# A third buffer pair for cell one-hots, and a new order of the work around it, in a graph layer of a GNN kernel

## The chip, the core and the metric

One core of a Trainium2 chip runs the whole program in one launch. The metric is the device time of one execution in microseconds (us); the time before is the median of three runs.

## What is computed

The input is 6250 nodes with 256 features each and 206250 directed edges (100000 pairs in both directions and one loop per node). The reference, cut to what matters here:

```
h   = layernorm(x)
z   = relu(conv(h, W1, b1));  z = conv(z, W2, b2)
x   = x + z / norm(z)                 # per row
x   = x + moe_ffn(layernorm(x))       # 8 experts, top 2
conv(z, W, b) = segment_sum((z @ W)[src] * dis[src] * dis[dst], dst) + b     # dis = 1/sqrt(degree)
```

## The kernel before

Nodes are taken in blocks of 128, NB = 49 blocks. A convolution is done as a product with a matrix of edge counts: for each pair (destination block d, source block s) there is a *cell*, a 128x128 count matrix. The first convolution builds all 49x49 cells, uses each at once, and stores them to HBM; the second convolution fetches them again. The change concerns the first convolution, where four engines work in one loop over d (23 turns of a loop with two blocks in it, and blocks 0, 47 and 48 written out).

For each block d, the work is in these steps. Three blocks are in flight at a time: d is aggregated, the slots of d+1 are filled, and the edges of d+2 are ranked.

- **Prefix (block d+2).** VectorE (DVE) makes `marks`, a one-hot of each edge in a window of 36 columns over its source block, and `pairs`. TensorE (PE) counts ranks in six chunks, `prefix(b, c)`, c = 0 to 5, all in one PSUM buffer; after each, ScalarE (ACT) empties it with `keep_prefix(b, c)` (L821), and the next chunk waits for that.
- **Rank (block d+2).** DVE waits for all six chunks and runs `hit` (L1572), `halve`, `window_sum` (L1583), `rank` and `keep_ranks`. `codes` and `marks` of block d+3 stand between them.
- **Slots (block d+1).** DVE makes three groups of `slot_hots` (L1601) from the ranks, and two `values` (L1566, the two halves of `values_buf`). PE multiplies them in `to_slots(b, j)`, j = 0 to 2 (L1106). ACT keeps the sum with `keep_slots` (L829, L830).
- **Cells (block d).** DVE makes cell one-hots in four units (`cell_hots(d, par, u, a)`, L1614; u is the unit, a is 0 for sources and 1 for destinations). A unit serves two batches of 7 cells, the last one a single batch. PE builds a batch with 7 matmuls in `build(r, d, q)` (L1118), q = 0 to 6; ACT copies it to SBUF with `take_cells` (L859); PE uses it in `aggregate` (L1136, 14 matmuls of 128x256).
- **Product (block d-1).** DVE adds the sums with `take_sums` (L1624), ACT scales them (`scale_agg`, L865), PE turns them (`turn_agg`, L1145), ACT does `cut_agg` (L872), PE multiplies by W2 (`agg_times`, L1153), ACT stores the product with `keep_product` (L880, L881), DVE makes its low half with `low2` (L1634).

Every engine has its own program, in the order written by hand; engines wait for each other only on semaphores. On PE that order is `rounds(d)`: for each q, `build` of batch q+1 (or of batch 0 of the next block), then `to_slots` (q = 1 to 3), `aggregate(q)`, and one or two chunks of the prefix. On DVE it is `block_hots(d)`, on ACT `block_cells(d)`.

The cell one-hots have two buffer pairs, and a unit u lies in pair u % 2. So unit 0 of block d+1 goes where unit 2 of block d lies, and waits until PE has built batch 5 of block d:

```
if not (first and u < 2):
    gate(dve, cells_counted, BATCHES * d + (2 * u if u >= 2 else u + 1))
```

`cells_counted` starts at 2 and rises by one with each batch. `src_t` (edge sources) and `dst_f` (edge destinations as float) are 1616 columns each in SBUF. They are read at the start and, for edges that found no slot, in a branch at the end (`if_left`); no instruction of that branch stands in this execution's trace.

Of the kernel before, what the change touches and what calls it, by code (L numbers as in the profile page):

```python
# [43 lines left out]
NBLK = 50  # L44
# [64 lines left out]
def build(nc, x, src, dst, dst_spans, W1, b1, W2, b2, router, w1, w3, w2, out):  # L109
    with ExitStack() as ctx:  # L110
# [26 lines left out]
        def graph_buf(n, dt=F32):  # L137
# [34 lines left out]

        cell_hot = [[shared[:, (2 * r + q) * hot_cols:(2 * r + q + 1) * hot_cols].bitcast(BF16).rearrange("p (g n t) -> p g n t", g=CELLS, t=2)
                     for q in range(2)] for r in range(2)]
        slot_hot = [shared[:, 4 * hot_cols + j * third_cols:4 * hot_cols + (j + 1) * third_cols].bitcast(BF16).rearrange("p (g n t) -> p g n t", g=THIRD // 2, t=2)
# [187 lines left out]
        def ps_cell(r, c):  # L363
            return ps[:, 2 * r + c // 4, (c % 4) * P:(c % 4 + 1) * P]
# [181 lines left out]
        def _(sp):  # L546
# [44 lines left out]
            with if_left(sp, left_regs):  # L591
                for r in range(2):
                    sp.wait_ge(rest_stored[r], 16 * (rests(r) + 1))
                sp.dma_start(gr_i[0:GP, :], dst_spans).then_inc(left_moved, 16)
                sp.wait_ge(left_phase, 1)
                sp.dma_start(bounds_dram.rearrange("(p q) c -> p (q c)", q=GQ), gbo[0:GP, :]).then_inc(left_moved, 16)
                sp.wait_ge(left_moved, 32)
                sp.dma_start(bounds, bounds_dram.rearrange("(a g) c -> a (g c)", a=1)).then_inc(left_moved, 16)
                sp.wait_ge(parts_made, NBLK)
                store_u(0)  # L600
                with sp.Fori(0, NB, 1) as b:
                    sp.wait_ge(rest_made, b + (NB + 1))
                    sp.dma_start(rest_rows(b), rest_now[0]).then_inc(rest_stored[0], 16)
                sp.wait_ge(parts2_made, 2 + 2 * NB)
                store_u(1)
                sp.wait_ge(rest_stored[0], 16 * (NB + rests(0) + 1))
                for r in range(2):
                    sp.wait_ge(u_stored[r], 16 * NBLK)
                sp.dma_start(left_sums[:, 0:NB], rest_dram[0:NB * P, :].rearrange("(b p) d -> p b d", p=P)).then_inc(left_moved, 16)
                sp.wait_ge(left_phase, 4)  # L610
                sp.dma_start(rest_dram[0:NB * P, :].rearrange("(b p) d -> p b d", p=P), left_sums[:, 0:NB]).then_inc(left_moved, 16)
                sp.wait_ge(left_moved, 80)

# [139 lines left out]
        def _(act):  # L753
# [129 lines left out]
            def block_cells(d, dr, stores, bucket=True, slots_of_next=True, first=False, last=False):  # L883


                for q in range(BATCHES):
                    if q + 1 < BATCHES:
                        take_cells(d, q + 1, (dr + q + 1) % 2, first)
                    elif not last:
                        take_cells(d + 1, 0, 1 - dr, False)  # L890
                    if q == 0 and not first:
                        scale_agg(d - 1)
                    if q == 2 and not first:
                        cut_agg(d - 1, 1 - dr)
                    if q == 4 and not first:
                        keep_product(d - 1, 1 - dr, stores)
                    if q == 3 and slots_of_next:
                        keep_slots(d + 1, 1 - dr, first)
                    if bucket and q < 5:
                        for c in ((0,), (1,), (2,), (3, 4), (5,))[q]:  # L900
                            keep_prefix(d + 2, c)
# [11 lines left out]
            with if_left(act, left_regs):  # L913
                def stage_ids(layer):
                    with act.Fori(0, ROUNDS, 1) as k:
                        for r in range(SLOTS):

                            gate(act, slot_free[r], k + (layer * ROUNDS + 1))
                            nc.scalar.copy(idx_ring[:, r, :], src_t[:, bass.ds((k * SLOTS + r) * JT, JT)]).then_inc(idx_staged[r], 1)

                stage_ids(0)
                act.wait_ge(left_phase, 3)
# [81 lines left out]
        def _(pe):  # L1004
# [105 lines left out]
            def build(r, d, q):  # L1110

                pe.wait_ge(cell_hots_made, UNITS * d + (q // 2 + 1))

                n = BATCHES * d + q
                pe.wait_ge(cells_ready, n + 1)
                for c in range(CELLS):
                    at = (q % 2) * CELLS + c
                    mm = nc.tensor.matmul(ps_cell(r, c), cell_hot[q // 2 % 2][0][:, at // 2, :, at % 2], cell_hot[q // 2 % 2][1][:, at // 2, :, at % 2],  # L1118
                                          start=True, stop=True, skip_group_check=True)
                mm.then_inc(cells_counted, 1)  # L1120
# [35 lines left out]
            def rounds(d, dr, bucket=True, slots_of_next=True, first=False, last=False):  # L1156


                for q in range(BATCHES):
# [4 lines left out]
                    if slots_of_next and 1 <= q <= 3:  # L1164
                        to_slots(d + 1, q - 1)
                    if bucket and q == 3:
                        prefix(d + 2, 3)
                    if first:
                        pe.wait_ge(parts_made, (q + 1) * CELLS)
                    aggregate(q, BATCHES * d + q, d, dr)  # L1170
                    if q == 1 and not first:
                        turn_agg(d - 1, 1 - dr)
                    if q == 3 and not first:
                        agg_times(d - 1, 1 - dr)
                    if bucket and q < 5:
                        prefix(d + 2, (0, 1, 2, 4, 5)[q])

# [66 lines left out]
            with if_left(pe, left_regs):  # L1244
                pe.wait_ge(left_moved, 48)
                pe.wait_ge(left_phase, 2)
# [141 lines left out]
        def _(dve):  # L1388
# [42 lines left out]
            dve.wait_ge(edges_loaded, 16)  # L1431
            v.tensor_copy(dst_f, dst_i)
            v.tensor_scalar(lo_i, dst_i, LO - 1, None, ALU.bitwise_and)
# [170 lines left out]
            def cell_hots(d, par, u, a, first=False):  # L1604
# [3 lines left out]
                if a == 0:  # L1608
                    if u == 0:
                        gate(dve, slots_kept, d + 1)  # L1610
                    if not (first and u < 2):
                        gate(dve, cells_counted, BATCHES * d + (2 * u if u >= 2 else u + 1))
                at = slots[:, par, a, u * UNIT:u * UNIT + cells_of].rearrange("p (g t) -> p g t", t=2)
                ins = v.tensor_tensor(cell_hot[u % 2][a][:, 0:cells_of // 2],  # L1614
                                      at.unsqueeze(2).to_broadcast([P, cells_of // 2, P, 2]),
# [39 lines left out]
            def block_hots(d, dr, bucket=True, slots_of_next=True, first=False, last=False):  # L1655
# [18 lines left out]
                if bucket:  # L1674
                    window, coming = load_windows(d + 2, 2)
                    ends(d + 2, window)
                    values(d + 2, 0)
                if not last:
                    cell_hots(d + 1, 1 - dr, 0, 0)
                if bucket:  # L1680
                    values(d + 2, 1)
                if not last:
                    cell_hots(d + 1, 1 - dr, 0, 1)
                if not first:
                    low2(d - 1, 1 - dr)
                if bucket:
                    hit(d + 2)
                    codes(d + 3, coming)
                    halve(d + 2)
                if not last:  # L1690
                    cell_hots(d + 1, 1 - dr, 1, 0)
                if bucket:
                    window_sum(d + 2)
                    marks(d + 3)
                    rank(d + 2, window)
                    keep_ranks(d + 2, window)
# [112 lines left out]
            with if_left(dve, left_regs):  # L1809
# [3 lines left out]

                dve.wait_ge(left_moved, 16)
                gr = gr_i[0:GP, :].rearrange("p (q e) -> p q e", q=GQ)
                v.tensor_reduce(gbi[0:GP, 0:GQ], gr, AX, ALU.min)
                left_then(1, v.tensor_reduce(gbi[0:GP, GQ:2 * GQ], gr, AX, ALU.max))
                left_then(2, v.tensor_scalar(gbi[0:GP, :], gbi[0:GP, :], 7, None, ALU.logical_shift_right))
                pair = gbo[0:GP, :].rearrange("p (q c) -> p q c", c=2)
                v.tensor_copy(pair[:, :, 0], gbi[0:GP, 0:GQ])  # L1820
                v.tensor_copy(pair[:, :, 1], gbi[0:GP, GQ:2 * GQ]).then_inc(left_phase, 1)
                with dve.Fori(0, NBLK, 1) as b:
                    one = bass.ds(b, 1)
                    v.tensor_tensor(acc_block(b), parts[:, 0, one, :].rearrange("p a d -> p (a d)"), parts[:, 1, one, :].rearrange("p a d -> p (a d)"), ALU.add).then_inc(left_step, 1)
                dve.wait_ge(left_step, 2 + NBLK)
                v.memset(tick[:, 0:1], 0.0).then_inc(left_phase, 1)
                dve.wait_ge(left_moved, 48)
                add_left(0)
                v.memset(tick[:, 0:1], 0.0).then_inc(left_phase, 1)
                with dve.Fori(0, NB, 1) as b:  # L1830
                    gate(dve, high2_made, b + (NB + 1))
                    v.scalar_tensor_tensor(half2(1, b), psM[0], scale2[:, bass.ds(b, 1)], half2(0, b), ALU.mult, ALU.subtract).then_inc(parts2_made, 1)
                left_then(3 + NBLK, v.tensor_scalar(dst_f, dst_f, 1.0, None, ALU.add))
                left_then(4 + NBLK, v.tensor_tensor(dst_f, dst_f, code, ALU.mult))
                left_then(5 + NBLK, v.tensor_scalar(dst_f, dst_f, -1.0, None, ALU.add))
                dve.wait_ge(left_moved, 64)
                add_left(1)
                v.memset(tick[:, 0:1], 0.0).then_inc(left_phase, 1)
                dve.wait_ge(left_moved, 80)
            v.memset(tick[:, 0:1], 0.0).then_inc(graph_over, 1)  # L1840
# [287 lines left out]
```

## Time and profile before

| | us |
|---|---|
| median of 3 runs (lowest, highest) | 2969.51 (2966.12, 2970.64) |
| the profiled execution, its own time | 2964.16 |
| its span in the trace | 2961.9 |
| busy in the span: PE, DVE, ACT | 2681.4, 1631.9, 961.7 |

The busy times are means over stages that differ: counting of degrees (up to some 220 us), preparation (to 300), the loop of the first convolution (300 to 1400), the second convolution (to 2080), the expert layer (to the end). Times in the rows below are microseconds from the start of the span. In a timeline, one row can stand for a run of like instructions, and the bracket at its end is the idle time of the engine before it and what ended it.

### The profile page before, as it was taken

What the parts mean: (1) busy time and instruction counts of PE and PEld (TensorE: products, weight loads), DVE (VectorE), ACT (ScalarE), POOL (GpSimd) and SP (SyncE); (2) the same over time, 40 slices, a digit from 0 to 9 for tenths busy, and PEclk for the clock granted to TensorE, in tenths of its full rate; (3) what the DMA queues carried; (4) which work ended last, traced back from release to release, by engine and by line L of the source; (5) the groups of instructions that cost most, each with busy time, mean ns of one, the idle gap of its engine ahead of it and who ended that gap; (6) DMA issues with size and microseconds to landing.
All of it is one profiled execution on the core that took longest, in us unless ns stands there. A gap on an engine that the chain in (4) does not pass through costs nothing.

```text
span 2961.9 us, 68329 instructions
## 1 busy us (share of the span) xinstructions
PE 2681.4 (91%) x21969; PEld 2171.5 (73%) x21970; DVE 1631.9 (55%) x3515; ACT 961.7 (32%) x1869; POOL 262.5 (9%) x210
## 2 busy tenths in 40 slices
PE   3976999999999999999899999994999999999998
PEld 2874777777777777777798898884677777777776
DVE  9987777777777777777223323334233333333333
ACT  1545445455455444544211111111222222222221
POOL 0000000000000000000002012213111111111112
PEclk9996999999999999999999999997999999999999
DMA  3000111111112121111477677665122212211211
GB/s 118 0 0 26 72 73 72 72 71 73 73 70 75 73 74 73 70 73 71 142 207 215 185 233 216 206 198 188 27 32 32 32 32 32 32 31 32 32 31 25
DMA packets 188126, 251.15 MB, mean 85 GB/s; under 512 B 25235, under 2 KB 184194, under 8 KB 187574
## 3 DMA queue, kind: packets, MB, share of 16 engines
q1 hardware_dynamic: 160096, 216.84, 23.1%
q0 software_dynamic: 20352, 26.26, 5.1%
q10 hardware_dynamic: 7596, 6.94, 0.7%
q8 instruction: 55, 0.90, 0.1%
q14 instruction: 27, 0.22, 0.0%
HBM read 131.14 MB, written 119.46 MB: 85 GB/s over the span
## 4 chain that ended last, share of the span: by engine, by line
PE 71%; DVE 13%; issue 9%; DVEq 2%; ACT 2%; DMA 1%; SPq 0%; POOL 0%; POOLq 0%; ACTq 0%
PE ps L1136 27%; PE ps L1322 17%; PE ps L1339 10%; PE ps L1106 3%; PE ps L1118 3%; PE ps L1331 2%; PE ps L1096 2%; DVE late L1583 2%; DVE late L1572 2%; DVE late L1601 2%; PE ps L1090 2%; PE ps L1153 1%; PE ps L1078 1%; ACT tiles L821 1%; DVE w L1483 1%
## 5 line engine op out<-in xcount | busy, mean ns | idle before, releaser
L1136 PE MATMUL ps<-w 128*128 128x256 f16 x4802 | 601.6, 279 | 9.4 <-issue 9.4
L1136 PE MATMUL ps<-acc,w 128*128 128x256 f16 x4802 | 546.9, 275 | 21.3 <-DMA w<-cells 21.3
L1136 PEld LDWEIGHTS ps<-acc,w 128*128 128x128 f16 x4802 | 473.1, 99 | 79.3 <-DMA w<-cells 16.4
L1136 PEld LDWEIGHTS ps<-w 128*128 128x128 f16 x4802 | 464.2, 100 | 74.8 <-issue 16.7
L1322 PE MATMUL ps<-w,tiles 128*128 x1696 | 507.3, 452 | 2.9 <-DVE hid L2025 2.2
L1614 DVE TENSOR_TENSOR late<-late,w 128x1792 bf16<-128x1792 bf16 (+1 forms) x392 | 381.9, 986 | 183.2 <-PE ps L1118 175.8
L1322 PEld LDWEIGHTS ps<-w,tiles 128*128 128x128 f32 x1696 | 321.8, 190 | 155.9 <-issue 5.1
L859 ACT CAST w<-ps 128x896 f16<-128x896 f32 x343 | 309.7, 903 | 127.0 <-PE ps L1118 117.7
L821 ACT ACTIVATE tiles<-ps 128x392 bf16<-128x392 f32 x294 | 185.2, 630 | 328.4 <-PE ps L1096 328.3
L734 POOL DMA_INDIRECT expert_lists<-late,pos_i x98 | 96.9, 989 | 1969.0 <-DVE pos_i L1966 1941.2
L2025 DVE TENSOR_TENSOR hid<-hid,ps 128x684 f32<-128x684 f32 x106 | 91.9, 867 | 311.6 <-PE ps L1331 294.2
L742 POOL DMA_INDIRECT out_rows<-tiles,token_i x106 | 165.1, 1557 | 725.3 <-issue 718.9
L1118 PE MATMUL ps<-late 128*128 128x128 bf16 x2401 | 200.8, 222 | 26.7 <-DVE late L1614 26.7
L2032 DVE COPY hid<-ps 114x768 f32<-114x768 f32 x106 | 101.5, 958 | 213.5 <-PE ps L1339 213.5
L1875 DVE TENSOR_TENSOR late<-w,ps 128x256 f32<-128x256 f32 x49 | 20.6, 421 | 338.5 <-PE ps L1136 338.5
L1118 PEld LDWEIGHTS ps<-late 128*128 128x128 bf16 x2401 | 149.7, 98 | 71.4 <-DVE late L1614 37.7
L1339 PE MATMUL ps<-acc,hid 114*128 x636 | 162.9, 392 | 3.5 <-DVE tiles L2054 3.5
L1566 DVE TENSOR_TENSOR hid<-w,late 128x1800 bf16<-128x1800 bf16 x98 | 107.0, 1093 | 97.5 <-PE ps L1106 96.8
L986 ACT ACTIVATE hid<-ps 128x684 f32<-128x684 f32 x106 | 78.6, 741 | 251.0 <-PE ps L1322 250.4
L1339 PE MATMUL ps<-late,hid 114*128 x636 | 154.8, 379 | 0.0
L1106 PE MATMUL ps<-hid,late 128*128 128x100 bf16 x1764 | 119.1, 221 | 35.1 <-DVE late L1601 35.1
L986 ACT ACT_TABLE_LOAD x52 | 66.7, 1283 | 243.1 <-PE ps L1322 243.1
(254 smaller groups left out, 3065.8 us busy)
## 6 DMA issues: line engine op xcount, KB each, us to landing
cells<-w SPq DMA_DIRECT2D x343, 224.0 KB, 1.9
w<-cells SPq DMA_DIRECT2D x343, 224.0 KB, 3.3
tiles<-expert_lists SPq DMA_DIRECT2D x106, 130.0 KB, 2.0
w<-rest_rows SPq DMA_DIRECT2D x49, 128.0 KB, 2.1
acc<-in_x SPq DMA_DIRECT2D x1, 6144.0 KB
late<-in_x SPq DMA_DIRECT2D x48, 128.0 KB, 2.1
out_rows<-late ACTq DMA_DIRECT2D x48, 128.0 KB, 3.1
w<-in_w SPq DMA_DIRECT2D x23, 237.0 KB, 3.1
```

The source lines that it names most:

```text
L742: pool.indirect_dma_start(out=out, out_offset=bass.IndirectOffsetOnAxis(ap=token_i[:, r:r + 1], axis=0), in_=yb[:, r, 0:D], in_offset=None ...
L821: nc.scalar.activation(near[:, c, :, 0:NB].rearrange("p g s t -> p g t s"), psPrefix.rearrange("p (g t) s -> p g t s", t=2), ACT.Relu).the ...
L859: nc.scalar.copy(cells[q].rearrange("p t n -> p (t n)"), ps[:, 2 * r:2 * r + 2, :].rearrange("p a n -> p (a n)")[:, 0:CELLS * P]).then_inc ...
L986: nc.scalar.activation(s1.rearrange("p (c n) -> p c n", c=2), ps[:, 0:2, 0:HH], ACT.Silu).then_inc(silu_made, 1)
L1106: mm = nc.tensor.matmul(psSlot, slot_hot[j][:, t // 2, :, t % 2], values_buf[:, :, n // 2, :, n % 2], start=n == 0, stop=n == WIN - 1, ski ...
L1118: mm = nc.tensor.matmul(ps_cell(r, c), cell_hot[q // 2 % 2][0][:, at // 2, :, at % 2], cell_hot[q // 2 % 2][1][:, at // 2, :, at % 2], sta ...
L1136: mm = nc.tensor.matmul(psSum[dr], cells[q][:, c], of[:, part, q * CELLS + c], start=q == 0 and c == 0 and part == 0, stop=q == BATCHES - ...
L1322: mm = nc.tensor.matmul(ps[:, 2 * a + c, 0:HH], xT[:, r, k], w13[:, a, k, bass.ds(e * HP + c * HH, HH)], start=k == 0, stop=k == KC - 1)
L1339: mm = nc.tensor.matmul(ps[:, 6, 0:D], hT[0:HC, c, :], w2_rows(c)[:, bass.ds(e * D, D)], start=c == 0, stop=c == NHC - 1)
L1566: v.tensor_tensor(values_buf[:, q], marks_buf, in_pairs(window_ends[:, q], SC), ALU.mult)
L1614: ins = v.tensor_tensor(cell_hot[u % 2][a][:, 0:cells_of // 2], at.unsqueeze(2).to_broadcast([P, cells_of // 2, P, 2]), pair_numbers.unsqu ...
L2032: v.tensor_copy(hT[0:HC].rearrange("p (a c) n -> p a (c n)", a=2), ps[0:HC, 4:6, 0:3 * P]).then_inc(hT_ready, 1)
```

## The change

It has three parts. A third pair of buffers for cell one-hots is laid over `src_t` and `dst_f`; units 0, 1, 2, 3 now go to pairs 0, 1, 2, 1, and the counts that a unit waits for follow from that. The copy that filled `dst_f` at the start is gone, and the branch for left edges loads both arrays again. On DVE both `values` stand together ahead of unit 0 of the next block, and `window_sum` and `marks` ahead of the first half of unit 1. The chunks of a block's prefix stand in four steps instead of five: PE runs chunks 2 and 3 in step q = 2 and chunks 4 and 5 in step q = 3, with `agg_times` in step 2 and `keep_product` (ACT) in step 3, each one step earlier than before.

```diff
+        cell_hot.append([cell_pairs(of[:, 0:hot_cols]) for of in (src_t.bitcast(F32), dst_f)])
+        HOT = (0, 1, 2, 1)
+        CELLS_BY = (4 - BATCHES, 2, 8 - BATCHES, 6)
...
# SP, in the branch for left edges
+                sp.dma_start(src_t, src).then_inc(left_moved, 16)
+                sp.dma_start(dst_f.bitcast(I32), dst).then_inc(left_moved, 16)
...
# ACT, block_cells
-                    if q == 4 and not first:
-                        keep_product(d - 1, 1 - dr, stores)
                     if q == 3 and slots_of_next:
                         keep_slots(d + 1, 1 - dr, first)
-                    if bucket and q < 5:
-                        for c in ((0,), (1,), (2,), (3, 4), (5,))[q]:
+                    if q == 3 and not first:
+                        keep_product(d - 1, 1 - dr, stores)
+                    if bucket and q < 4:
+                        for c in ((0,), (1,), (2, 3), (4, 5))[q]:
                             keep_prefix(d + 2, c)
...
# PE, rounds
-                    if bucket and q == 3:
-                        prefix(d + 2, 3)
+                    if bucket and q in (2, 3):
+                        prefix(d + 2, 2 * q - 2)
                     aggregate(q, BATCHES * d + q, d, dr)
-                    if q == 3 and not first:
+                    if q == 2 and not first:
                         agg_times(d - 1, 1 - dr)
-                    if bucket and q < 5:
-                        prefix(d + 2, (0, 1, 2, 4, 5)[q])
+                    if bucket and q < 4:
+                        prefix(d + 2, (0, 1, 3, 5)[q])
...
# DVE, at the start
-            v.tensor_copy(dst_f, dst_i)
...
# DVE, cell_hots
-                    if not (first and u < 2):
-                        gate(dve, cells_counted, BATCHES * d + (2 * u if u >= 2 else u + 1))
+                    if not (first and u < 3):
+                        gate(dve, cells_counted, BATCHES * d + CELLS_BY[u])
...
# DVE, block_hots
                     values(d + 2, 0)
+                    values(d + 2, 1)
                 if not last:
                     cell_hots(d + 1, 1 - dr, 0, 0)
-                if bucket:
-                    values(d + 2, 1)
-                if not last:
                     cell_hots(d + 1, 1 - dr, 0, 1)
                 if not first:
                     low2(d - 1, 1 - dr)
                     hit(d + 2)
                     codes(d + 3, coming)
                     halve(d + 2)
+                    window_sum(d + 2)
+                    marks(d + 3)
                 if not last:
                     cell_hots(d + 1, 1 - dr, 1, 0)
                 if bucket:
-                    window_sum(d + 2)
-                    marks(d + 3)
                     rank(d + 2, window)
                     keep_ranks(d + 2, window)
```

## Rows read from the trace of the kernel before

**Rows 1.** The page: GB/s that the DMA engines moved, 40 slices of 74 us.

```profile
GB/s 118 0 0 26 72 73 72 72 71 73 73 70 75 73 74 73 70 73 71 142 207 215 185 233 216 206 198 188 27 32 32 32 32 32 32 31 32 32 31 25
```

**Rows 2.** Waits inside the loop: total us, times, longest us.

```profile
DVE late L1614 <- PE ps L1118: 162.5, 64, 3.2
...
DVE hid L1566 <- PE ps L1106: 94.4, 46, 2.4
...
PE ps L1106 <- DVE late L1601: 34.3, 46, 0.9
PE ps L1118 <- DVE late L1614: 25.1, 46, 2.0
PE ps L1078 <- DVE w L1548: 24.4, 45, 0.6
```

**Rows 3.** Timeline of PE: start us, us. `to_slots(d+1, 0)` of several blocks, one aggregate.

```profile
299.85 0.76 PE L1106 MATMUL ps<-hid,late 128*128 128x100 bf16 x12 [0.87 <-DVE late L1601]
...
707.09 1.18 PE L1106 MATMUL ps<-hid,late 128*128 128x100 bf16 x12 [0.74 <-DVE late L1601]
708.08 2.85 PE L1136 MATMUL ps<-w 128*128 128x256 f16 x14
...
732.21 0.77 PE L1106 MATMUL ps<-hid,late 128*128 128x100 bf16 x12 [0.74 <-DVE late L1601]
...
755.36 0.76 PE L1106 MATMUL ps<-hid,late 128*128 128x100 bf16 x12 [0.74 <-DVE late L1601]
...
1400.24 1.18 PE L1106 MATMUL ps<-hid,late 128*128 128x100 bf16 x12 [0.75 <-DVE late L1601]
```

**Rows 4.** Timeline of PE inside one block: `to_slots` j = 2, chunk 3, aggregate, agg_times, chunk 4.

```profile
739.03 0.74 PE L1106 MATMUL ps<-hid,late 128*128 128x100 bf16 x12
739.61 0.30 PE L1078 MATMUL ps<-w,less_upper 128*128 128x294 bf16 x1
...
740.37 1.70 PE L1136 MATMUL ps<-w 128*128 128x256 f16 x14
741.91 1.03 PE L1153 MATMUL ps<-late,tiles 128*128 128x256 f32 x4
742.77 0.30 PE L1078 MATMUL ps<-w,less_upper 128*128 128x294 bf16 x1
```

**Rows 5.** Timeline of DVE, two blocks of the loop.

```profile
721.70 1.09 DVE L1566 TENSOR_TENSOR hid<-w,late 128x1800 bf16<-128x1800 bf16 x1
...
737.93 0.18 DVE L1557 COPY late<-w 128x72 bf16 x1
739.92 1.09 DVE L1566 TENSOR_TENSOR hid<-w,late 128x1800 bf16<-128x1800 bf16 x1 [1.82 <-PE ps L1106]
744.26 1.09 DVE L1614 TENSOR_TENSOR late<-late,w 128x1792 bf16<-128x1792 bf16 x1 [3.24 <-PE ps L1118]
745.27 1.09 DVE L1566 TENSOR_TENSOR hid<-w,late 128x1800 bf16<-128x1800 bf16 x1
...
747.67 1.09 DVE L1572 TENSOR_TENSOR late<-tiles,w 128x1800 bf16<-128x1800 bf16 x1
...
748.91 0.63 DVE L1578 TENSOR_TENSOR late<-late 128x900 bf16<-128x900 bf16 x1
```

**Rows 6.** Timeline of ACT in the same block: chunk 3 kept, `keep_product`, chunk 5 kept.

```profile
740.56 0.63 ACT L821 ACTIVATE tiles<-ps 128x392 bf16<-128x392 f32 x1
...
745.19 0.48 ACT L880 ACTIVATE tiles<-ps,rest_scale 128x256 f32<-128x256 f32 x1
...
746.34 0.64 ACT L821 ACTIVATE tiles<-ps 128x392 bf16<-128x392 f32 x1 [0.30 <-PE ps L1096]
```

**Rows 7.** Windows: us, busy by engine, granted TensorE clock, DMA share, GB/s.

```profile
705.00:710.00 5.00, 3.96 (x32) 2.85 (x31) 5.00 (x8) 1.77 (x3) 0.00 (x0) 0.70 0.17 64
710.00:715.00 5.00, 5.00 (x53) 3.96 (x51) 3.08 (x6) 2.07 (x4) 0.00 (x0) 0.96 0.08 30
```

**Rows 8.** Timeline of DVE at the start: the copy to `dst_f`.

```profile
5.55 1.00 DVE L1432 CAST late<-w 128x1616 f32<-128x1616 int32 x1
```

More of the change, by code:

```diff
@@ L170, in build, with cell_pairs @@
         rows = shared[:, 0:SLOTS * JT * D].bitcast(F16).rearrange("p (s j d) -> p s j d", s=SLOTS, j=JT)
-        cell_hot = [[shared[:, (2 * r + q) * hot_cols:(2 * r + q + 1) * hot_cols].bitcast(BF16).rearrange("p (g n t) -> p g n t", g=CELLS, t=2)
-                     for q in range(2)] for r in range(2)]
+        def cell_pairs(flat):
+            return flat.bitcast(BF16).rearrange("p (g n t) -> p g n t", g=CELLS, t=2)
+        cell_hot = [[cell_pairs(shared[:, (2 * r + q) * hot_cols:(2 * r + q + 1) * hot_cols]) for q in range(2)] for r in range(2)]
+        cell_hot.append([cell_pairs(of[:, 0:hot_cols]) for of in (src_t.bitcast(F32), dst_f)])
+        HOT = (0, 1, 2, 1)
+        CELLS_BY = (4 - BATCHES, 2, 8 - BATCHES, 6)
         slot_hot = [shared[:, 4 * hot_cols + j * third_cols:4 * hot_cols + (j + 1) * third_cols].bitcast(BF16).rearrange("p (g n t) -> p g n t", g=THIRD // 2, t=2)
@@ L594, in _ @@
                 sp.dma_start(gr_i[0:GP, :], dst_spans).then_inc(left_moved, 16)
+                sp.wait_ge(left_moved, 16)
+                sp.dma_start(src_t, src).then_inc(left_moved, 16)
+                sp.wait_ge(left_moved, 32)
+                sp.dma_start(dst_f.bitcast(I32), dst).then_inc(left_moved, 16)
                 sp.wait_ge(left_phase, 1)
                 sp.dma_start(bounds_dram.rearrange("(p q) c -> p (q c)", q=GQ), gbo[0:GP, :]).then_inc(left_moved, 16)
-                sp.wait_ge(left_moved, 32)
+                sp.wait_ge(left_moved, 64)
                 sp.dma_start(bounds, bounds_dram.rearrange("(a g) c -> a (g c)", a=1)).then_inc(left_moved, 16)
@@ L611, in _ @@
                 sp.dma_start(rest_dram[0:NB * P, :].rearrange("(b p) d -> p b d", p=P), left_sums[:, 0:NB]).then_inc(left_moved, 16)
-                sp.wait_ge(left_moved, 80)
+                sp.wait_ge(left_moved, 112)
             def fetch_cells(d, q):
@@ L919, in stage_ids @@
                             nc.scalar.copy(idx_ring[:, r, :], src_t[:, bass.ds((k * SLOTS + r) * JT, JT)]).then_inc(idx_staged[r], 1)
+                act.wait_ge(left_moved, 48)
                 stage_ids(0)
@@ L1117, in build @@
                     at = (q % 2) * CELLS + c
-                    mm = nc.tensor.matmul(ps_cell(r, c), cell_hot[q // 2 % 2][0][:, at // 2, :, at % 2], cell_hot[q // 2 % 2][1][:, at // 2, :, at % 2],
+                    mm = nc.tensor.matmul(ps_cell(r, c), cell_hot[HOT[q // 2]][0][:, at // 2, :, at % 2], cell_hot[HOT[q // 2]][1][:, at // 2, :, at % 2],
                                           start=True, stop=True, skip_group_check=True)
@@ L1244, in _ @@
             with if_left(pe, left_regs):
-                pe.wait_ge(left_moved, 48)
+                pe.wait_ge(left_moved, 80)
                 pe.wait_ge(left_phase, 2)
@@ L1610, in cell_hots @@
                         gate(dve, slots_kept, d + 1)
-                    if not (first and u < 2):
-                        gate(dve, cells_counted, BATCHES * d + (2 * u if u >= 2 else u + 1))
+                    if not (first and u < 3):
+                        gate(dve, cells_counted, BATCHES * d + CELLS_BY[u])
                 at = slots[:, par, a, u * UNIT:u * UNIT + cells_of].rearrange("p (g t) -> p g t", t=2)
-                ins = v.tensor_tensor(cell_hot[u % 2][a][:, 0:cells_of // 2],
+                ins = v.tensor_tensor(cell_hot[HOT[u]][a][:, 0:cells_of // 2],
                                       at.unsqueeze(2).to_broadcast([P, cells_of // 2, P, 2]),
@@ L1812, in left_then @@
                     dve.wait_ge(left_step, n)
-                dve.wait_ge(left_moved, 16)
+                dve.wait_ge(left_moved, 48)
+                left_then(1, v.tensor_copy(dst_f, dst_f.bitcast(I32)))
                 gr = gr_i[0:GP, :].rearrange("p (q e) -> p q e", q=GQ)
                 v.tensor_reduce(gbi[0:GP, 0:GQ], gr, AX, ALU.min)
-                left_then(1, v.tensor_reduce(gbi[0:GP, GQ:2 * GQ], gr, AX, ALU.max))
-                left_then(2, v.tensor_scalar(gbi[0:GP, :], gbi[0:GP, :], 7, None, ALU.logical_shift_right))
+                left_then(2, v.tensor_reduce(gbi[0:GP, GQ:2 * GQ], gr, AX, ALU.max))
+                left_then(3, v.tensor_scalar(gbi[0:GP, :], gbi[0:GP, :], 7, None, ALU.logical_shift_right))
                 pair = gbo[0:GP, :].rearrange("p (q c) -> p q c", c=2)
@@ L1824, in _ @@
                     v.tensor_tensor(acc_block(b), parts[:, 0, one, :].rearrange("p a d -> p (a d)"), parts[:, 1, one, :].rearrange("p a d -> p (a d)"), ALU.add).then_inc(left_step, 1)
-                dve.wait_ge(left_step, 2 + NBLK)
+                dve.wait_ge(left_step, 3 + NBLK)
                 v.memset(tick[:, 0:1], 0.0).then_inc(left_phase, 1)
-                dve.wait_ge(left_moved, 48)
+                dve.wait_ge(left_moved, 80)
                 add_left(0)
@@ L1832, in _ @@
                     v.scalar_tensor_tensor(half2(1, b), psM[0], scale2[:, bass.ds(b, 1)], half2(0, b), ALU.mult, ALU.subtract).then_inc(parts2_made, 1)
[L1833 to L1836, printed above, removed]
+                left_then(4 + NBLK, v.tensor_scalar(dst_f, dst_f, 1.0, None, ALU.add))
+                left_then(5 + NBLK, v.tensor_tensor(dst_f, dst_f, code, ALU.mult))
+                left_then(6 + NBLK, v.tensor_scalar(dst_f, dst_f, -1.0, None, ALU.add))
+                dve.wait_ge(left_moved, 96)
                 add_left(1)
                 v.memset(tick[:, 0:1], 0.0).then_inc(left_phase, 1)
-                dve.wait_ge(left_moved, 80)
+                dve.wait_ge(left_moved, 112)
             v.memset(tick[:, 0:1], 0.0).then_inc(graph_over, 1)
```

## The prediction

> **What bounds the kernel now.** I read the page's slices first: up to about 1400 us the DMA engines move some 72 GB/s, in the second convolution three times that [rows 1], so transfers do not bind the loop. Then the waits inside the loop. PE is the engine with the most work, yet it waits in every block, 46 times each, for three things that DVE makes: slot one-hots (34.3 us), cell one-hots (25.1) and marks (24.4), together 83.8 us or 1.82 us a block. DVE in turn waits for PE: 162.5 us before cell one-hots (PE had not built the batch whose buffer they take) and 94.4 us before `values` (PE had not used the slots) [rows 2]. Neither is full; they wait for each other in turn.
>
> The pace is the distance between two starts of `to_slots(d+1, 0)`. From 299.85 to 1400.24 us there are 46 blocks, 23.92 us each. A block at full clock takes 23.15 us (732.21 to 755.36), but the one from 707.09 to 732.21 took 25.12 [rows 3]. The difference is the clock: after the waits, the granted clock was 0.70 over 705 to 710 us [rows 7], a mix of the two levels 1.2 and 2.4 GHz, and an aggregate took 2.85 us there against 1.70 [rows 3, 4].
>
> The closed chain of one block follows from the timelines. On DVE the first half of unit 0 of the next block starts only at 744.26 after 3.24 us of idling for batch 5. Behind it, with no gap, come the second `values`, the second half of unit 0, `low2` and then `hit` at 747.67. ACT keeps chunk 5 of the prefix, for which `hit` also waits, from 746.34 to 746.98 [rows 5, 6]. So two things end nearly together: the buffer of unit 0, and 0.7 us before it the last chunk. From the second `values` (745.27) all is one run of DVE work to the slot one-hots that release PE at 755.36: 10.09 us. In the block that ends with the loop's jump it is 10.51 (721.70 to 732.21), so the jump costs DVE 0.42 [rows 3, 5].
>
> **The change, part by part.**
>
> *Third buffer pair.* Unit 0 no longer waits for batch 5, as its pair was last read by batches 0 and 1. The 3.24 us go. What is late next on DVE is the first `values`: its buffer is free only when PE ran `to_slots` j = 2 of the block before it. DVE reaches it at about 738.1, PE lets it go at 739.92, 0.89 us after that `to_slots` started [rows 4, 5]. This wait stays. Units 1 and 3 still share a pair; unit 1 waits for batch 6, which PE builds three microseconds or more before DVE comes to it in the new order, so I cost it at nothing.
>
> *Order on DVE.* No instruction of the block is added or dropped. `window_sum` now stands right behind `halve`, whose result it needs; before, an unrelated instruction lay between. `halve` takes 0.63 us [rows 5]; I add 0.2 for a wait that overlap hid before (bounds 0.0 and 0.5).
>
> *Four steps of the prefix.* On PE, chunk 3 and `agg_times` now stand ahead of `to_slots` j = 2 instead of behind it: 0.76 us (739.61 to 740.37) and 0.86 (741.91 to 742.77) [rows 4]. That lengthens the way from j = 0 to j = 2 from 6.82 us (732.21 to 739.03) to 8.44 [rows 3, 4]. This is a cost, as the `values` wait for j = 2. Its return is an earlier chunk 5. ACT is free after `keep_slots` 1.53 us behind the start of j = 2 (740.56 minus 739.03), runs `keep_product` in at most 0.96 (two of 0.48) and keeps chunk 4 in 0.63, so until 3.12 [rows 4, 6]. PE would want chunk 5 at 0.58 + 0.76 + 1.54 = 2.88 (j = 2, chunk 4, an aggregate) [rows 4], so it waits some 0.3 us there. Chunk 5 is then kept by about 3.2 + 0.76 + 0.2 + 0.64 = 4.8 us behind j = 2.
>
> *The new closed chain.* DVE starts the first `values` 0.89 behind j = 2, then needs 1.01 for each of the two `values` and the two halves of unit 0 and 0.39 for `low2`, and reaches `hit` at 5.3. That is later than 4.8, so DVE and not the prefix sets the pace, and `keep_product` and the 0.3 us on PE are covered; without those 0.5 us of cover, each further delay of ACT would count in full. The sum for a block:
>
> - PE, from j = 0 to j = 2: 8.44
> - until the first `values`: 0.89
> - DVE from there to the next j = 0: the old run of 10.09, with the first `values` and the first half of unit 0 now in it (two of 1.01), and 0.2: 12.31
>
> together 21.64, and 22.06 in the block with the jump; the mean is 21.85. Before, it was 23.15 and 23.57, mean 23.36, at full clock, and 23.92 with the clock's losses [rows 3, 5].
>
> Does PE arrive in time? A block at full clock held 23.36 minus 1.82 of waiting, 21.54 us of PE work, and a little less, since a waiting engine's last matmul is shown as busy to its end. With the 0.3 us it arrives about when DVE does. Marks are ready some 2 us before PE asks, unit 1 some 0.3. So PE's waits shrink from three of 1.82 us to about 0.3 to 0.6, and I take it that the clock then stays at its upper level. Gain of the loop: 46 x (23.92 - 21.85) = 95 us.
>
> By the Trainium skill, page "Perfetto Trace Analysis", section Optimization Strategy, a gap that repeats on the engine that should be saturated can mean too few buffers. Read that way the added pair would end the gaps and PE's own work would set the pace; the time would be that of rival 2 below. The 94.4 us before `values`, a buffer that the change does not double, speak against that.
>
> *The rest.* The copy to `dst_f` takes 1.00 us [rows 8] in a run of DVE work that everything waits for: -0.9. The blocks written out ahead of the loop and behind it change alike; I give them one block's gain, -2. The writes of unit 2 at another address might be slower; they lie ahead of the first `values`, where DVE would be idle for 0.89 + 8.44 minus its other work, over 3 us, so even twice the 1.09 us for both halves is hidden; ahead of another wait it would cost 2.2. Stores of cells go from 72 to 79 GB/s, far below what the second convolution moves [rows 1]. SP gets no new DMA in the loop; its store of the product waits behind the store of batch 5 as before. The two loads and further waits stand in a branch that is not taken.
>
> Sum: 2964.16 - 95 - 0.9 - 2 = 2866 on the scale of the profiled execution. The median of the three runs is 5.35 us above that execution; on that scale 2871.
>
> **The rivals.**
>
> 1. *The clock still falls.* The closed chain is as computed, but PE's remaining wait of up to 0.66 us behind each jump is enough for it. Then the difference of 23.92 and 23.36 stays: 46 x 0.56 = 26 us back, 2897. For it: a fall came after waits of 0.54 to 0.74 us each, on the mean, three in a row [rows 2, 3]. Against it: what is left is one such wait. The Trainium skill, page "TensorE: Matmul & The Clock Gate", Part 1, says that the clock rests at its lower level and activity lifts it; the rows agree with that order of events (0.70, then 0.96 after the waits) [rows 7], but not on how small a wait is harmless.
> 2. *PE becomes the bound.* If DVE loses less than I add, PE's work sets the pace at about 21.4: 46 x 2.5 + 3 = 118 us, 2851.
> 3. *Only the buffer helps.* ACT keeps the chunks no earlier than now; `hit` then gains only the 0.6 us between 746.98 with its wake-up and 747.67: 46 x 0.6 = 28, 2942. Against it stands the cover of 0.5 us above.
> 4. *Slower.* One mechanism: ACT is the new wait. `cut_agg`, `keep_slots` and `keep_product` now stand in front of `keep_prefix` in the steps with two chunks, and PE, which runs in order, cannot go on to `to_slots` without the kept chunk. If PE waited out `keep_product` (0.96), a `keep_prefix` (0.63) and a `take_cells` of about 0.9, 2.5 us a block, the block would take 24.35 and the time 2989. It decides from 2.07 us a block on. Against it: between chunks 2 and 3 PE has an aggregate and `agg_times`, 2.4 us, to cover ACT; and between a chunk and the next with only a build and a `to_slots` in between, PE showed no wait before (no idle time at 739.61) [rows 4].
> 5. *No change.* A further wait that the trace hides takes DVE's place.
>
> **Chances and range.** Forecast 0.64, rival 1 0.14, rival 2 0.09, rival 3 0.05, rival 4 0.05, rival 5 0.03. A measurement of this kernel tells some 0.2% (6 us) from no change. Faster are the first four, 0.92; the same 0.03; slower 0.05. The forecast's own range is 2859 to 2889: 0.3 us a block either way for the added 0.2 and the wake-up times. The range for 8 in 10 is 2843 to 2905: it takes in the forecast, rival 1 and most of rival 2.
>
> **What would show it.** In the loop: the distance of two j = 0 starts 21.6 and 22.1 in turn; DVE's wait for PE before cell one-hots (L1614) near zero, and its wait before `values` (L1566) up from 2.1 us a block to about 3; PE's waits for marks and for cell one-hots gone and one for slot one-hots left, under 0.7 us; `hit` with no wait of its own; the granted clock at 1.00 in the loop. I am wrong if PE waits for ACT's kept chunks by more than 0.5 us a block, if `hit` waits for the prefix, or if aggregates of 2.8 us still occur.

## The result and the profile after

The changed kernel takes 2866.34 us, the median of 4 runs (2865.4 to 2869.43), against 2967.82 for the kernel before on the same chip (4 runs, 2962.52 to 2970.64): a ratio of 0.966, 95% interval 0.9645 to 0.9679, or 101.5 us less. Forecast were 2871 us and a range of 2843 to 2905.

The profiled execution took 2869.43 us with a span of 2867.2. `to_slots` is now on line 1116. Its rows with a bracket are the starts of `to_slots(d+1, 0)` and answer to [rows 3]; the one at 720.30 is j = 2, and behind it stand chunk 4 of the prefix, the aggregate and chunk 5 of the same block, as in [rows 4] (timeline of PE):

```profile
296.06 0.76 PE L1116 MATMUL ps<-hid,late 128*128 128x100 bf16 x12 [0.88 <-DVE late L1610]
...
711.85 0.77 PE L1116 MATMUL ps<-hid,late 128*128 128x100 bf16 x12 [0.30 <-DVE late L1610]
...
720.30 0.75 PE L1116 MATMUL ps<-hid,late 128*128 128x100 bf16 x12
720.89 0.30 PE L1088 MATMUL ps<-w,less_upper 128*128 128x294 bf16 x1
...
721.64 1.70 PE L1146 MATMUL ps<-w 128*128 128x256 f16 x14
723.18 0.31 PE L1088 MATMUL ps<-w,less_upper 128*128 128x294 bf16 x1
...
733.96 0.77 PE L1116 MATMUL ps<-hid,late 128*128 128x100 bf16 x12 [0.75 <-DVE late L1610]
...
755.64 0.76 PE L1116 MATMUL ps<-hid,late 128*128 128x100 bf16 x12 [0.29 <-DVE late L1610]
...
1302.78 0.77 PE L1116 MATMUL ps<-hid,late 128*128 128x100 bf16 x12 [0.74 <-DVE late L1610]
```

Two kinds of block alternate, 22.11 us (711.85 to 733.96) and 21.68 (to 755.64). No long ones are left among them. From 296.06 to 1302.78 the 46 blocks take 1006.72 us, 21.89 each, where they took 23.92 [rows 3]: 93.7 us less. The way from j = 0 to j = 2 is 8.45 us (711.85 to 720.30).

The waits inside the loop (total us, times, longest), to be read against [rows 2]:

```profile
DVE hid L1575 <- PE ps L1116: 158.5, 46, 3.5
...
PE ps L1116 <- DVE late L1610: 24.7, 47, 0.9
...
DVE late L1623 <- issue: 7.2, 22, 0.4
...
PE ps L1128 <- DVE late L1623: 0.5, 1, 0.5
```

DVE's 162.5 us of waiting for a batch to be built are gone. What is left ahead of cell one-hots (L1623) is 7.2 us of the loop's jump. The wait before `values` rose from 94.4 to 158.5 us. PE waits for slot one-hots alone, apart from 0.5 us once: 0.54 us a block on the mean instead of 1.82, and by the rows above some 0.75 in a block with the jump and 0.30 in one without.

One block on DVE, as [rows 5] (timeline of DVE): the last instruction ahead of the wait, the two `values`, `hit`, `halve`, `window_sum`, and the second half of unit 1 behind the jump:

```profile
717.58 0.17 DVE L1566 COPY late<-w 128x72 bf16 x1
721.20 2.10 DVE L1575 TENSOR_TENSOR hid<-w,late 128x1800 bf16<-128x1800 bf16 x2 [3.45 <-PE ps L1116]
...
725.62 1.08 DVE L1581 TENSOR_TENSOR late<-tiles,w 128x1800 bf16<-128x1800 bf16 x1
...
726.86 0.63 DVE L1587 TENSOR_TENSOR late<-late 128x900 bf16<-128x900 bf16 x1
727.63 1.09 DVE L1592 TENSOR_REDUCE late<-late 128x36 f32<-128x900 bf16 x1
...
731.48 1.09 DVE L1623 TENSOR_TENSOR late<-late,w 128x1792 bf16<-128x1792 bf16 x1 [0.33 <-issue]
```

From `values` at 721.20 DVE does not stop until the jump, and `hit` has no wait of its own. On ACT (timeline, as [rows 6]) `keep_product` is followed by chunk 4, and chunk 5 is kept until 724.69, 0.93 us before `hit`:

```profile
721.77 0.47 ACT L889 ACTIVATE hid<-ps,rest_scale 128x256 f32<-128x256 f32 x1
722.14 0.47 ACT L890 ACTIVATE acc<-ps,scale 128x256 f32 x1
722.50 0.63 ACT L830 ACTIVATE tiles<-ps 128x392 bf16<-128x392 f32 x1
724.06 0.63 ACT L830 ACTIVATE tiles<-ps 128x392 bf16<-128x392 f32 x1 [0.93 <-PE ps L1106]
```

The windows around the wait, as [rows 7], and the whole loop (us, busy by engine, clock, DMA share, GB/s): the granted clock is 1.00 throughout, and cells are stored at 79 GB/s.

```profile
295.50:1305.00 1009.50, 984.64 (x10415) 804.98 (x10416) 830.37 (x1200) 538.26 (x922) 0.00 (x0) 1.00 0.22 79
705.00:710.00 5.00, 5.00 (x54) 4.56 (x53) 4.71 (x9) 2.72 (x3) 0.00 (x0) 1.00 0.45 164
710.00:715.00 5.00, 4.70 (x52) 3.54 (x50) 5.00 (x8) 1.77 (x3) 0.00 (x0) 1.00 0.25 92
```

Outside the loop: it begins 3.8 us earlier (296.06 against 299.85), and from its last j = 0 to the second convolution it is 38.9 us instead of 41.9. From there to the end the same code took 1519.7 us before and 1525.5 here. A second profile of the changed kernel has 296.80, 40.9 and 1516.1 in these three places. So a profile of one execution moves by 2 us in the second place and by 9 in the third on its own, and differences of that size belong to no edit.

### The profile page after: what moved, and what is told of

Its sections match the earlier page's. It is cut to its first block, busy times and chain, and to the rows that moved or that the text cites. A ratio compares the mean times of both kernels' runs of the same rounds, so it can differ in the third digit from the quotient of the medians.

```text
span 2867.2 us, 68328 instructions
## 1 busy us (share of the span) xinstructions
PE 2646.8 (92%) x21969; PEld 2155.5 (75%) x21970; DVE 1628.8 (57%) x3514; ACT 954.5 (33%) x1869; POOL 262.3 (9%) x210
## 4 chain that ended last, share of the span: by engine, by line
PE 65%; DVE 19%; issue 11%; DVEq 2%; DMA 1%; ACT 1%; SPq 1%; POOLq 0%; ACTq 0%
PE ps L1146 23%; PE ps L1332 17%; PE ps L1349 10%; DVE late L1623 5%; PE ps L1116 3%; PE ps L1341 2%; DVE hid L1575 2%; PE ps L1128 2%; DVE late L1581 2%; DVE late L1610 2%; PE ps L1163 1%; PE ps L1106 1%; DVE w L1492 1%; DVE late L1587 1%; PE ps L1100 1%
## 5 line engine op out<-in xcount | busy, mean ns | idle before, releaser
L1146 PE MATMUL ps<-w 128*128 128x256 f16 x4802 | 581.9, 273 | 9.5 <-issue 9.5
L1146 PEld LDWEIGHTS ps<-w 128*128 128x128 f16 x4802 | 451.3, 98 | 73.6 <-issue 22.3
L1623 DVE TENSOR_TENSOR late<-late,w 128x1792 bf16<-128x1792 bf16 (+1 forms) x392 | 377.1, 984 | 15.3 <-issue 7.2
L2040 DVE COPY hid<-ps 114x768 f32<-114x768 f32 x106 | 101.5, 957 | 213.5 <-PE ps L1349 213.5
L1610 DVE TENSOR_TENSOR late<-late,w 128x1536 bf16<-128x1536 bf16 x147 | 135.6, 950 | 0.2
```

What stands on the lines that cost most here:

```text
L1146: mm = nc.tensor.matmul(psSum[dr], cells[q][:, c], of[:, part, q * CELLS + c], start=q == 0 and c == 0 and part == 0, stop=q == BATCHES - ...
L1610: v.tensor_tensor(slot_hot[j], in_pairs(window_ranks[:, j * THIRD:(j + 1) * THIRD], P), number_pairs(THIRD // 2, P), ALU.is_equal).then_in ...
L1623: ins = v.tensor_tensor(cell_hot[HOT[u]][a][:, 0:cells_of // 2], at.unsqueeze(2).to_broadcast([P, cells_of // 2, P, 2]), pair_numbers.unsq ...
L2040: v.tensor_copy(hT[0:HC].rearrange("p (a c) n -> p a (c n)", a=2), ps[0:HC, 4:6, 0:3 * P]).then_inc(hT_ready, 1)
```

## The experiments

The theory is the closed chain of the prediction: PE from j = 0 to j = 2, then DVE from `values` to the next slot one-hots. The rivals are that too few buffers were the cause (then PE binds once they are there), that the late prefix was the cause, and that PE or ACT sets the pace by now. Each time is compared with the kernel before that ran on the same chip in the same session. The changed kernel ran again beside the first three:

> The changed kernel once more, beside the other three on the same chip, as what they are compared with. Every theory: 2866 within 4 us.

Measured: 2863.26 us, 0.9664 of before (0.9647 to 0.9681). Its loop took 1006.80 us from the first j = 0 to the last.

**The buffer alone.** The changed kernel with the orders on DVE, PE and ACT as before:

```diff
                     values(d + 2, 0)
+                if not last:
+                    cell_hots(d + 1, 1 - dr, 0, 0)
+                if bucket:
                     values(d + 2, 1)
                 if not last:
-                    cell_hots(d + 1, 1 - dr, 0, 0)
                     cell_hots(d + 1, 1 - dr, 0, 1)
...
-                        for c in ((0,), (1,), (2, 3), (4, 5))[q]:
+                        for c in ((0,), (1,), (2,), (3, 4), (5,))[q]:
...
# agg_times, keep_product, window_sum and PE's chunks likewise back in their old steps
```

> The third buffer pair alone (with the copy to dst_f gone); the orders on VectorE, TensorE and ScalarE as before. Closed-chain theory: values, unit 0 and the other half run through early, but low2 waits for the product as it is kept now and hit waits for chunk 5, so hit starts only some 0.56 us earlier in a block: distance of two j = 0 starts 22.6 and 23.0 us instead of 23.15 and 23.57, and since TensorE still waits some 1.3 us a block, between none and all of the 0.56 us a block that the clock costs stays. Time 2915 to 2940. Rival (too few buffers were the cause): TensorE becomes the bound with this alone, 2850 to 2870.

Measured: 2934.44 us, 0.989 (0.987 to 0.9909), 31 us less. Timelines of PE and of DVE, one block:

```profile
534.31 0.76 PE L1116 MATMUL ps<-hid,late 128*128 128x100 bf16 x12 [0.74 <-DVE late L1610]
...
556.91 0.76 PE L1116 MATMUL ps<-hid,late 128*128 128x100 bf16 x12 [0.74 <-DVE late L1610]
...
579.93 0.77 PE L1116 MATMUL ps<-hid,late 128*128 128x100 bf16 x12 [0.74 <-DVE late L1610]
```

```profile
548.43 0.48 DVE L1643 SCALAR_TENSOR_TENSOR acc<-ps,scale,acc 128x256 f32 x1 [2.29 <-ACT acc L890]
549.22 1.10 DVE L1581 TENSOR_TENSOR late<-tiles,w 128x1800 bf16<-128x1800 bf16 x1 [0.31 <-ACT tiles L830]
```

The blocks at full clock take 22.60 and 23.02 us; others take some 24.2, and the mean of 46 is 23.34, so the clock still costs 0.5 us a block. DVE's wait for the batch became a wait of 2.29 us in `low2` for the product and 0.31 in `hit` for chunk 5: those were next in line. The rival of too few buffers, which had 2850 to 2870, falls.

**The order alone.** The kernel before with the new order on PE and ACT:

```diff
-                        for c in ((0,), (1,), (2,), (3, 4), (5,))[q]:
+                        for c in ((0,), (1,), (2, 3), (4, 5))[q]:
...
-                    if q == 3 and not first:
+                    if q == 2 and not first:
                         agg_times(d - 1, 1 - dr)
...
# keep_product in step 3; two buffer pairs and DVE's order as before
```

> The four steps of the prefix alone (TensorE and ScalarE order of the changed kernel), two buffer pairs and the VectorE order as before. Closed-chain theory: batch 5 is built some 0.7 us later behind j = 0, unit 0 waits for that batch, and all behind it moves by as much: distance 23.85 and 24.25, with the clock's losses some 24.6, so slower than before by 20 to 35 us: 2988 to 3003. Rival (the late prefix was the cause): faster than before by 20 us or more, since chunk 5 is kept 1.8 us earlier.

Measured: 3013.42 us, 1.0166 (1.0146 to 1.0187), so 48 us slower. Timelines of PE and of DVE:

```profile
622.65 0.76 PE L1106 MATMUL ps<-hid,late 128*128 128x100 bf16 x12 [0.74 <-DVE late L1601]
646.91 0.76 PE L1106 MATMUL ps<-hid,late 128*128 128x100 bf16 x12 [0.74 <-DVE late L1601]
672.47 1.18 PE L1106 MATMUL ps<-hid,late 128*128 128x100 bf16 x12 [0.69 <-DVE late L1601]
```

```profile
635.40 1.09 DVE L1614 TENSOR_TENSOR late<-late,w 128x1792 bf16<-128x1792 bf16 x1 [2.31 <-PE ps L1118]
```

A block with the jump at full clock takes 24.26 us (622.65 to 646.91), as the chain says; the one behind it 25.56, with a granted clock of 0.76 over its first microseconds (645 to 650). Unit 0 still waits for batch 5, which PE now builds later. The mean of 45 blocks is 24.96, of which 24.08 is the chain; the clock took 0.88 a block, more than the 0.56 that I had carried over from before. That is what the expectation missed, and why the time lies 10 us above its range of 2988 to 3003. The rival of the late prefix falls: alone, the earlier prefix is a loss.

**`window_sum` one place later.** One step back, towards the old order:

```diff
                     halve(d + 2)
-                    window_sum(d + 2)
-                    marks(d + 3)
                 if not last:
                     cell_hots(d + 1, 1 - dr, 1, 0)
                 if bucket:
+                    window_sum(d + 2)
+                    marks(d + 3)
```

> The changed kernel with one step back: the first half of unit 1 stands again between halve and window_sum, so that window_sum has no wait for halve. Closed-chain theory: the 0.2 us of that wait go in every block, distance 21.45 and 21.87, time 9 us less than the changed kernel: 2857. Rival (TensorE is the bound by now): no difference, 2866.

Measured: 2856.34 us, 0.9627 (0.9611 to 0.9643), 7 us under the changed kernel beside it. Two blocks take 43.31 us (timeline of PE) against 43.79, 0.24 a block:

```profile
688.88 0.76 PE L1116 MATMUL ps<-hid,late 128*128 128x100 bf16 x12 [0.56 <-DVE late L1610]
...
710.33 0.76 PE L1116 MATMUL ps<-hid,late 128*128 128x100 bf16 x12
...
732.19 0.76 PE L1116 MATMUL ps<-hid,late 128*128 128x100 bf16 x12 [0.55 <-DVE late L1610]
```

On DVE the step behind `halve` is 0.54 us here, where the changed kernel has 0.77 (726.86 to 727.63):

```profile
703.89 0.63 DVE L1587 TENSOR_TENSOR late<-late 128x900 bf16<-128x900 bf16 x1
704.43 1.09 DVE L1623 TENSOR_TENSOR late<-late,w 128x1792 bf16<-128x1792 bf16 x1
```

So a quarter of a microsecond on DVE is worth a quarter on PE, and the order of these two was a small loss in the change. Over the whole loop that is 10.9 us in the two profiles (1006.80 to 995.92), of which the time shows 7.

**A spare product in the idle time and in the chain.** The changed kernel with one more instruction of 1.0 us on DVE, once ahead of the first `values` and once behind the second:

```diff
                     ends(d + 2, window)
+                    v.tensor_tensor(hits, marks_buf, marks_buf, ALU.mult).then_inc(spare_made, 1)    # one kernel
                     values(d + 2, 0)
                     values(d + 2, 1)
+                    v.tensor_tensor(hits, marks_buf, marks_buf, ALU.mult).then_inc(spare_made, 1)    # the other
...
+                    gate(dve, spare_made, d + 1)
                     hit(d + 2)
```

> The changed kernel with one spare product of 128x1800 on VectorE in every block (about 1.0 us, its result is never used), put ahead of the first values, where VectorE waits some 3.4 us for j = 2. Closed-chain theory: hidden, the time stays at 2864 within 4 us. Rival (VectorE has too much work altogether): 1.0 us in each of 47 blocks, 2911.

> The same spare product behind the second values, so inside the run that the closed chain counts. Closed-chain theory: every block 1.0 us longer, distances 22.7 and 23.1, 47 us more: 2911, and up to 26 us on top if the longer wait of TensorE lets the clock fall again. Rival (TensorE or the prefix sets the pace): less than half of that, under 2887.

Measured: 2865.02 us ahead of `values` (0.9664, 0.965 to 0.9679), no different from the changed kernel; 2939.62 behind them (0.9921, 0.9906 to 0.9936), 75 us more. In the first, DVE's wait before `values` shrank by the length of the instruction, from 3.45 to 2.44 us (107.5 us over 44). The second, in a timeline of PE:

```profile
699.57 0.77 PE L1117 MATMUL ps<-hid,late 128*128 128x100 bf16 x12 [0.75 <-DVE late L1611]
...
722.75 0.80 PE L1117 MATMUL ps<-hid,late 128*128 128x100 bf16 x12 [0.74 <-DVE late L1611]
...
747.11 0.76 PE L1117 MATMUL ps<-hid,late 128*128 128x100 bf16 x12 [0.74 <-DVE late L1611]
```

The blocks are 22.68 and 23.19 us where the clock holds (here 23.18), a full microsecond more, and some are 24.36: the waits of PE have grown to 1.5 us a block (31.2 and 30.5 us over 41 blocks) and the clock falls again (0.83 over 720 to 725 us). In the profile the loop is 72 us longer than that of the changed kernel: by the blocks at full clock 48 of them are the instruction, and the other 24 are the clock. One instruction of the same length costs nothing or 75 us by where it stands, and DVE's total work says neither.

**The third `to_slots` earlier.** If the chain is the bound, shortening the way to j = 2 must bring PE to its own limit. On top of the later `window_sum`:

```diff
-                    if slots_of_next and 1 <= q <= 3:
+                    if slots_of_next and 1 <= q <= 2:
                         to_slots(d + 1, q - 1)
...
                     aggregate(q, BATCHES * d + q, d, dr)
...
-                    if q == 2 and not first:
-                        agg_times(d - 1, 1 - dr)
+                    if slots_of_next and q == 2:
+                        to_slots(d + 1, 2)
                     if bucket and q < 4:
                         prefix(d + 2, (0, 1, 3, 5)[q])
+                    if q == 2 and not first:
+                        agg_times(d - 1, 1 - dr)
```

> The changed kernel with window_sum as in the run that put it later, and on TensorE the third to_slots pulled from step 3 into step 2, right behind the aggregate, with chunk 3 and agg_times behind it. Nothing else moves. Closed-chain theory: the way from j = 0 to j = 2 shrinks by 2.04 us (a build, a chunk, agg_times), the chain falls under TensorE's own work of 21.25 us a block, and TensorE becomes the bound: distances near 21.3, 26 us less than the changed kernel, 2838. Rival (hit would then wait for chunk 5, which does not move): the chain ends at 20.9 and 21.3 by that way as well, so nothing is lost; if ScalarE's order holds chunk 4 or the slots back by over a microsecond, no gain over 2857.

Measured: 2860.18 us, 0.9651 (0.9638 to 0.9664): 3 to 4 of the 26 us, and no gain at all over the kernel with the later `window_sum` that it builds on (2856.34). The way from j = 0 to j = 2 is 6.40 us (713.53 to 719.93) instead of 8.45, as intended, and PE's waits for slot one-hots are gone. But every block takes 21.81 us, against a mean of 21.66 there, as a new wait took their place, ahead of chunk 5 (timeline of PE):

```profile
713.53 0.75 PE L1116 MATMUL ps<-hid,late 128*128 128x100 bf16 x12
...
719.93 0.76 PE L1116 MATMUL ps<-hid,late 128*128 128x100 bf16 x12
...
725.51 0.31 PE L1088 MATMUL ps<-w,less_upper 128*128 128x294 bf16 x1 [0.40 <-ACT tiles L830]
...
735.34 0.75 PE L1116 MATMUL ps<-hid,late 128*128 128x100 bf16 x12
```

ACT keeps chunk 4 only behind `keep_slots` and `keep_product`. That is the case that the expectation named, though it needed 0.4 us and not over a microsecond, since PE had nothing to spare. DVE, too, waits 1.6 us a block there, ahead of unit 0 for `keep_slots` (71.2 us over 44), but PE waits for nothing that DVE makes. The next kernel differs in ACT's order alone, which moves both forward:

```diff
-                    if q == 3 and slots_of_next:
-                        keep_slots(d + 1, 1 - dr, first)
-                    if q == 3 and not first:
-                        keep_product(d - 1, 1 - dr, stores)
-                    if bucket and q < 4:
-                        for c in ((0,), (1,), (2, 3), (4, 5))[q]:
+                    if bucket and q < 3:
+                        for c in ((0,), (1,), (2, 3))[q]:
                             keep_prefix(d + 2, c)
+                    if q == 2 and slots_of_next:
+                        keep_slots(d + 1, 1 - dr, first)
+                    if bucket and q == 3:
+                        keep_prefix(d + 2, 4)
+                    if q == 3 and not first:
+                        keep_product(d - 1, 1 - dr, stores)
+                    if bucket and q == 3:
+                        keep_prefix(d + 2, 5)
```

> The order with the third to_slots in step 2, and on ScalarE keep_slots at the end of step 2 and keep_product behind chunk 4 instead of ahead of it. In the run before, TensorE was busy without a stop except for 0.40 us a block ahead of chunk 5, for which ScalarE had to keep chunk 4 behind keep_product. If that wait is what ate the gain: it goes, VectorE's chain stays under TensorE's work, distances near 21.35, some 20 us less than that run: 2840. Rival (TensorE has as much work in this order whatever it waits for): 2856 to 2860 as before.

Measured: 2835.22 us, 0.9563 (0.9546 to 0.958), the fastest of all: 126 us under the kernel before, where the change was 102 under its own, and 5 us below the 2840 that were expected. PE has no wait left (timeline of PE, then the window of the loop):

```profile
701.01 0.75 PE L1120 MATMUL ps<-hid,late 128*128 128x100 bf16 x12
...
722.25 0.75 PE L1120 MATMUL ps<-hid,late 128*128 128x100 bf16 x12
...
743.48 0.75 PE L1120 MATMUL ps<-hid,late 128*128 128x100 bf16 x12
```

```profile
320.00:1280.00 960.00, 959.45 (x10220) 797.27 (x10218) 817.47 (x1175) 529.73 (x904) 0.00 (x0) 1.00 0.22 82
```

Every block takes 21.24 us, with the jump or without it. That is PE's own work: it is busy for 959.45 of the 960 us, so there is no wait left in the loop for an order to remove.

## Why the prediction held, and where its steps were off

- *The closed chain.* Forecast 21.64 and 22.06 us a block, measured 21.68 and 22.11. Its terms: 8.44 from j = 0 to j = 2, measured 8.45; 0.89 until `values`, measured 0.90 (720.30 to 721.20); `values` to the next j = 0 with the jump 12.73, measured 12.76 (721.20 to 733.96). The loop gained 93.7 us where 95 were forecast. The runs with one part alone show why the buffer and the four steps of the prefix had to be counted together: -31 and +48 us apart, -102 in one kernel. Of the third part, the order on DVE, only `window_sum` was run by itself, and it was a small loss; the two `values` side by side were not tried alone, and the chain counts the same work for them in either order. One reading was loose: the block of 25.12 us ends with the jump, so of its 1.97 us over 23.15 the clock took 1.55 and the jump 0.42. The sum goes by means and is not touched.
- *The wait behind `halve`.* 0.2 was allowed. The step from `halve` to `window_sum`, which waits for it, is 0.77 us, and to an instruction that does not wait for it 0.54, so the wait costs 0.23; the run with a later `window_sum` gave 0.24 us a block back. The Trainium skill, page "VectorE: DVE Perf Modes", section The DRAIN you can't avoid, says that eight copies took as long with a semaphore after each of them as with one after the last. No run here takes a semaphore away: `halve` sets its own in both orders, and what the traces price is the next instruction's wait for it.
- *ACT under cover.* This step was mis-sized: I gave `keep_product` two full durations, 0.96 us, and PE a wait of 0.3 us before chunk 5. ACT's steps overlap (722.14 and 722.50 follow at 0.37 and 0.36), chunk 4 was kept in time, and chunk 5 followed 1.54 us behind the aggregate without a wait. `hit` came 5.32 us behind j = 2 (5.3 forecast), but chunk 5 was kept at 4.39 instead of 4.8, so the cover was 0.9 us and not 0.5. The time did not hang on it.
- *The clock.* It stayed at its upper level, as forecast, and gave the 0.56 us a block back. Rival 1 did not happen, though the wait that was to stay "under 0.7 us" is some 0.75 in the blocks with the jump. The spare product in the chain shows the loss returning, once PE waits 1.5 us a block.
- *PE's own work.* The prediction had 21.54 us and "a little less", so that PE with its 0.3 us of waiting would arrive about when DVE does; rival 2 put it at about 21.4. It is 21.24, reached only with three further edits, and in the changed kernel PE is early by 0.54 us a block. By the Trainium skill, page "Perfetto Trace Analysis", section Optimization Strategy, a repeating gap can mean too few buffers; read that way the added pair would have brought it, but alone it gave 2934.
- *The rest.* Mis-sized: 2.9 us were allowed for the start and the blocks written out. One profile of the changed kernel gained 6.8 there (3.8 before the loop, 3.0 behind it), the other 4.0 (3.1 and 1.0). Where that comes from was not tried. As the code behind moves by 9 us on its own, and the median of the kernel before was 1.7 us lower this time, what lies between 2871 and 2866 is not settled by the profiles. The forecast's own range, 2859 to 2889, is not quite what it is worked out from: 0.3 us a block either way makes 2857 to 2885.
- *DVE's wait before `values`* was to rise to about 3 us and is 3.45.

## What to carry to other kernels

Where two engines wait for each other in every turn, draw the closed chain, with its two hand-overs, and time it from the timeline; busy shares and the longest wait show neither its length nor what comes next. Ask of each buffer that you add what the freed engine will wait for next, and move that earlier in the same edit: here each half alone gave a third of the gain or a loss. When the chain falls below an engine's own work, every small wait of that engine counts in full (with the 0.40 us ahead of chunk 5 went 0.57 a block, 21.81 against 21.24), so look at the order on the engines that had slack until then.

## What the runs showed of the hardware

PE does the same work in a block in all of these kernels, and the clock's price rose with PE's waits. At 0.5 us of waiting a block the granted clock was 1.00 over 320 to 1280 us (the changed kernel). At 1.3 us (the buffer alone) and 1.5 us (the spare product in the chain) it was 0.98, and some 0.5 us a block were lost. At 1.8 us (before) it was 0.97 and the loss 0.56; at 2.4 us (the order alone) 0.96 and 0.88. Most of these waits were under a microsecond by themselves; the longest regular ones were 1.13 us for marks in the order alone and 1.05 for cell one-hots in the spare product. A single wait of 0.75 us in a block lost nothing (the changed kernel). Whether it is the sum, the number or the closeness of the waits that decides, these runs do not tell apart.

So a stall that the chain prices at 1.0 us a block cost 1.6 (75 us over 47 blocks), and the change, which took 1.47 us a block off the chain (23.36 to 21.89), got the clock's 0.56 on top. The jump of DVE's loop cost 0.42 us a turn where the chain ran through it (0.43 in the changed kernel), and nothing in the last kernel, where PE sets the pace and every block takes 21.24.
